# Expert tiles that gather their own rows and add to the output, token lists from one-hot products, and an input loaded in a small and a large part

**Profile.** One profiled execution on the slowest core, in us unless ns is written; L12 is line 12 of the kernel. 1 busy time (PEld: TensorE's weight loads), 2 busy tenths in 40 slices (PEclk: granted clock), 3 DMA queues, 4 the chain that ended last, 5 costly groups with the idle time before them and its releaser, 6 DMA issues. The chain is left out here.

```text
span 3238.3 us, 49887 instructions
## 1 busy us (share of the span) xinstructions
PE 2707.3 (84%) x15652; PEld 1846.4 (57%) x15653; DVE 1524.2 (47%) x3191; ACT 1168.4 (36%) x4437; POOL 842.2 (26%) x921
## 2 busy tenths in 40 slices
PE   2889879989889979999999988989881599999980
PEld 1555544545468867777777664444460366666650
DVE  3555656666643334454444556777752122222213
ACT  0444436565642224433333435656540011111110
POOL 1343433333322202221112222323225200000017
PEclk9889889999999989999999999999975799999995
DMA  7000000000000010000000003000031100100005
GB/s 270 1 0 0 0 20 11 19 11 17 3 1 0 0 30 1 0 0 0 0 0 0 0 3 140 7 15 7 7 105 68 55 32 29 32 32 32 32 27 152
DMA packets 71644, 93.83 MB, mean 29 GB/s; under 512 B 15905, under 2 KB 59553, under 8 KB 71073
## 3 DMA queue, kind: packets, MB, share of 16 engines
q1 hardware_dynamic: 59808, 58.47, 5.6%
q0 software_dynamic: 11776, 34.62, 3.0%
HBM read 61.60 MB, written 31.46 MB: 29 GB/s over the span
## 5 line engine op out<-in xcount | busy, mean ns | idle before, releaser
L635 ACT ACTIVATE l1a_probs<-l1a_score,l1a_negmax 128x144 f32<-128x144 f32 x512 | 187.2, 383 | 337.0 <-DVE l1a_negmax L768 337.0
L1343 PE MATMUL tile_h<-moe_w,tile_rowsT 128*128 x576 | 268.2, 609 | 2.3 <-DVE tile_rowsT L1409 0.6
L1397 ACT ACTIVATE tile_hid<-tile_h 128x512 f32<-128x512 f32 x144 | 86.0, 597 | 504.0 <-PE tile_h L1343 504.0
L1365 PE MATMUL tile_y<-moe_w,tile_hidT 128*128 x1152 | 260.5, 379 | 0.6 <-DVE tile_hidT L1417 0.6
L1365 PEld LDWEIGHTS tile_y<-moe_w,tile_hidT 128*128 128x128 f32 x1152 | 219.0, 190 | 60.6 <-issue 34.8
L1423 DVE COPY tile_res<-tile_y 128x256 f32<-128x256 f32 x72 | 30.6, 425 | 449.4 <-PE tile_y L1365 449.4
L635 ACT ACTIVATE l0x_probs<-l0x_score,l0x_negmax 128x128 f32<-128x128 f32 x512 | 180.5, 375 | 91.7 <-DVE l0x_negmax L768 91.5
L635 ACT ACTIVATE l1x_probs<-l1x_score,l1x_negmax 128x128 f32<-128x128 f32 x512 | 180.5, 374 | 91.7 <-DVE l1x_negmax L768 91.7
L387 POOL TENSOR_TENSOR l1x_probs<-l1x_probs,l1x_rinv 128x512 f32<-128x512 f32 x128 | 133.1, 1040 | 300.0 <-DVE l1x_rinv L782 300.0
L387 POOL TENSOR_TENSOR l0x_probs<-l0x_probs,l0x_rinv 128x512 f32<-128x512 f32 x128 | 132.4, 1040 | 282.6 <-DVE l0x_rinv L784 282.6
L385 POOL TENSOR_TENSOR l1a_mem_probs<-l1a_probs,l1a_rinv 128x64 f32<-128x64 f32 x128 | 37.4, 292 | 616.4 <-DVE l1a_rinv L784 616.1
(11 more groups left out here) (287 smaller groups left out, 6713.7 us busy)
## 6 DMA issues: line engine op xcount, KB each, us to landing
moe_rows_in<-zero SPq DMA_DIRECT2D x9, 1024.0 KB, 10.6
tile_rows<-moe_rows_in SPq DMA_DIRECT2D x72, 128.0 KB, 2.0
moe_rows_out<-tile_res POOLq DMA_DIRECT2D x72, 128.0 KB, 2.2
moe_w<-in_moe_w POOLq DMA_DIRECT2D x8, 1024.0 KB, 15.2
moe_w<-in_moe_w SPq DMA_DIRECT2D x8, 1024.0 KB, 12.2
x_res<-in_x SPq DMA_DIRECT2D x2, 2048.0 KB, 11.3
l0x_ctx<-in_ctx SPq DMA_DIRECT2D x8, 512.0 KB, 3.6
l1x_ctx<-in_ctx SPq DMA_DIRECT2D x8, 512.0 KB, 3.5
```

The lines of the kernel that those rows point to most:

```text
L635: nc.scalar.activation(probs[:, s % held, n, :], score[s % ring][:, n, 0:keys], ACT.Exp, bias=negmax[:, s % held, n:n + 1], accum_out=rsum ...
L1343: mm = nc.tensor.matmul(h_ps[half][:], rowsT[:, k % 2, c, :], w1[:, c, bass.ds(e * HID + half * 512, 512)], start=(c == 0), stop=(c == DC ...
L1365: mm = nc.tensor.matmul(y_ps[:], hidT[:, f, :], w2[:, f, bass.ds(e * D, D)], start=(f == 0), stop=(f == FC - 1))
L1397: nc.scalar.activation(hid[:, half * 512:(half + 1) * 512], h_ps[half][:], ACT.Silu).then_inc(h_ready, 1)
```

**Timings so far.**

- median of three runs: 3238.21 us
- profiled execution: its time, its span: 3240.04 us, 3238.3 us
- busy: PE, DVE, ACT, POOL: 2707.3, 1524.2, 1168.4, 842.2 us
- chain that ended last: POOL 1%, DMA 1% (the fetches of the last block)
- 0 to 54 us: PE 0.00 us busy, DVE 14.02, 364 GB/s
- 54 to 86 us: PE 22.91 us busy
- 2460 to 2540 us: PE 0.00 us busy, POOL 58.00
- 2620 to 3120 us: PE 498.77 us busy, granted clock 1.00
- 3120 to 3238 us: PE 22.01 us busy, POOL 62.78
- POOL, elementwise, 128x64 and 128x512: 292 ns and 1040 ns each
- page: tile hidden layer, output layer on PE: 268.2 and 260.5 us for 72 tiles

**Computes.**

```python
def _layernorm(x, axis=-1, eps=1e-05):
    m = jnp.mean(x, axis=axis, keepdims=True)
    v = jnp.var(x, axis=axis, keepdims=True)
    return (x - m) / jnp.sqrt(v + eps)
...
    def _L1_ffn_ref(hidden_states, router_w, w1, w2, expert_scale):
        B, S, D, F_DIM, E, TOPK = (2, 256, 256, 1024, 8, 2)
        b, s, d = hidden_states.shape
        xf = hidden_states.reshape(-1, d)
        logits = xf @ router_w.T
        probs = jax.nn.softmax(logits, axis=-1)
        top_w, top_idx = jax.lax.top_k(probs, TOPK)
        top_w = jax.nn.softmax(top_w, axis=-1)
        combine = jnp.sum(jax.nn.one_hot(top_idx, E, dtype=xf.dtype) * top_w[..., None], axis=1)
        h = jax.nn.silu(jnp.einsum('td,efd->tef', xf, w1))
        y = jnp.einsum('tef,edf->ted', h, w2)
        y = y * expert_scale[None, :, None]
        out = jnp.einsum('te,ted->td', combine, y)
        return out.reshape(b, s, d)
    x = x + _L0_attn_ref(_layernorm(x, axis=-1), L0_attn_ln_g, L0_attn_ln_b, L0_attn_w_qkv, L0_attn_w_out)
    x = x + _L0_xattn_ref(ctx_1024, ctx_1024, _layernorm(x, axis=-1), mask_Bx1x1xS2_if1, L0_xattn_Wv, L0_xattn_Wk, L0_xattn_Wq, L0_xattn_Wo, L0_xattn_bo)
    x = x + _L0_ffn_ref(_layernorm(x, axis=-1), L0_ffn_w_gate, L0_ffn_w_up, L0_ffn_w_down)
    x = x + _L1_attn_ref(_layernorm(x, axis=-1), L1_attn_gamma, L1_attn_w_qkv, L1_attn_w_out, L1_attn_pm_k, L1_attn_pm_v)
    x = x + _L1_xattn_ref(_layernorm(x, axis=-1), ctx_1024, ctx_1024, mask_BxSxS2_bf0, L1_xattn_W_Q, L1_xattn_W_K, L1_xattn_W_V, L1_xattn_W_O)
    x = x + _L1_ffn_ref(_layernorm(x, axis=-1), L1_ffn_router_w, L1_ffn_w1, L1_ffn_w2, L1_ffn_expert_scale)
    return x
```

**Modification.** The start block loads the first four windows of x, then the weights of the first attention stage, then the other 28 windows; it takes the statistics of four windows. Those of the other 28 are taken inside the attention stage, on VectorE between the normalisation of the first group and its further work. The expert input buffer and its zeros are gone. The router writes one table in DRAM with the normalised rows and, behind each row, its eight expert weights (1,056 bytes a row). For each of the 64 (window, choice) pairs VectorE makes a 128x128 one-hot of the place within a tile, GpSimd a 128x72 one-hot of the tile times the token number, and TensorE sums their products: the result lists, for each tile, the token of each of its 128 places. Every tile gathers its rows with an indirect transfer, is weighed as it is copied from PSUM, and goes out by an indirect transfer that adds to the output rows, which x was stored to at the start of the router block. Empty places go to one extra window of the output. The last block is gone.

```diff
+def attention_block(nc, core, name, kind, heads, dh, w, loads, scale, beside=None, rest=None):
...
         @block.sync
         def _(sp):
+            if rest is not None:
+                rest.load(sp)
...
                 queries(0)
+                if rest is not None:
+                    rest.scalar(act)
...
             def first():
                 normalise_windows(0)
+                if rest is not None:
+                    rest.vector(dve)
...
+class Rest:
+
+
+    def __init__(self, nc, core, begin, x_loaded, start_loads):
+        self.nc, self.core, self.begin, self.x_loaded, self.load = nc, core, begin, x_loaded, start_loads
+
+    def vector(self, dve):
+        dve.wait_ge(self.x_loaded, 16)
+        with dve.Fori(self.begin, WINDOWS) as b:
+            self.nc.vector.bn_stats(self.core.raw[:, bass.ds(b, 1), :], self.core.x[:, bass.ds(b, 1), :]).then_inc(self.core.counted, 1)
+        dve.wait_ge(self.core.counted, WINDOWS)
+        statistics_vector(self.nc, self.core, dve, 1, 1e-5, slice(self.begin, WINDOWS))
+
+    def scalar(self, act):
+        statistics_scalar(self.nc, self.core, act, 1, slice(self.begin, WINDOWS))
...
+ROW = D + EXPERTS
+LIST_BUFS = 3
...
-        rows_in = w["rows_in"]
-        rows_out = nc.dram_tensor("moe_rows_out", [SLOTS, D], F32, kind="Internal").ap()
+        table = nc.dram_tensor("moe_table", [WINDOWS * P, ROW], F32, kind="Internal").ap()
+        sums = out.rearrange("b p d -> (b p) d")
...
+        take, put = sb("take", [P, TILES], U32), sb("put", [P, TILES], U32)
+        chosen = sb("chosen", [P, TILES, EXPERTS])
+        out_set = sem("out_set")
...
             @block.sync
             def _(sp):
+                sp.dma_start(out[0:WINDOWS].rearrange("b p d -> p b d"), core.x[:]).then_inc(out_set, 16)
+                sp.dma_start(out[WINDOWS], core.x[:, 0, :]).then_inc(out_set, 16)
                 w2_loads.start(sp)
+                sp.wait_ge(table_ready, 1)
+                sp.dma_start(table.rearrange("(b p) d -> p b d", p=P), xn[:]).then_inc(table_set, 16)
+                sp.wait_ge(table_set, 16)
 
             @block.gpsimd
             def _(pool):
-                zeros.wait(pool)
-                pool.wait_ge(slots_ready, TOPK)
-                for b in range(WINDOWS):
-                    for k in range(TOPK):
-                        pool.indirect_dma_start(rows_in, bass.IndirectOffsetOnAxis(slot_u[k][:, b:b + 1], 0), xn[:, b, :], None).then_inc(scattered, 16)
-                pool.wait_ge(scattered, 16 * WINDOWS * TOPK)
+                loads.wait(pool)
+                pool.wait_ge(places_ready, 1)
+                for n in range(WINDOWS * TOPK):
+                    b, k = divmod(n, TOPK)
+                    if n >= LIST_BUFS:
+                        pool.wait_ge(list_added, n - LIST_BUFS + 1)
+                    nc.gpsimd.tensor_scalar(is_tile[:, n % LIST_BUFS, :], w["tile_no"][:, 0:TILES], place[:, 1, k, b:b + 1], w["token"][:, b:b + 1],
+                                            ALU.is_equal, ALU.mult).then_inc(is_tile_ready, 1)
...
+                for n in range(WINDOWS * TOPK):
+                    pe.wait_ge(is_place_ready, n + 1)
+                    pe.wait_ge(is_tile_ready, n + 1)
+                    nc.tensor.matmul(list_ps[:], is_place[:, n % LIST_BUFS, :], is_tile[:, n % LIST_BUFS, :], start=(n == 0),
+                                     stop=(n == WINDOWS * TOPK - 1)).then_inc(list_added, 1)
...
+                share = xn[:, :, D:ROW]
+                dve.wait_ge(step, done)
+                v.tensor_tensor(t8[:], hot1, wide(gate[0]), ALU.mult)
+                v.tensor_tensor(share, hot2, wide(gate[1]), ALU.mult).then_inc(step, 1)
+                dve.wait_ge(step, done + 1)
+                v.tensor_tensor(share, share, t8[:], ALU.add).then_inc(step, 1)
+                dve.wait_ge(step, done + 2)
+                v.tensor_tensor(share, share, w["scale"][:].unsqueeze(1).broadcast_to(shape), ALU.mult).then_inc(table_ready, 1)
...
+                v.tensor_scalar(place_i[:, 0, :, :], slot_i, P - 1, None, ALU.bitwise_and)
+                v.tensor_scalar(place_i[:, 1, :, :], slot_i, P.bit_length() - 1, None, ALU.arith_shift_right).then_inc(step, 1)
+                done += 1
+                dve.wait_ge(step, done)
+                v.tensor_copy(place, place_i).then_inc(places_ready, 1)
+                dve.wait_ge(places_ready, 1)
+                for n in range(WINDOWS * TOPK):
+                    b, k = divmod(n, TOPK)
+                    if n >= LIST_BUFS:
+                        dve.wait_ge(list_added, n - LIST_BUFS + 1)
+                    v.tensor_scalar(is_place[:, n % LIST_BUFS, :], w["tile_no"][:], place[:, 0, k, b:b + 1], None, ALU.is_equal).then_inc(is_place_ready, 1)
 
                 tiles8 = [P, TILES, EXPERTS]
...
+                dve.wait_ge(list_added, WINDOWS * TOPK)
+                v.tensor_scalar(empty, list_ps[:], 0.0, w["spare"][:], ALU.is_equal, ALU.mult)
+                v.tensor_scalar(listed, list_ps[:], -1.0, None, ALU.add).then_inc(step, 1)
+                dve.wait_ge(step, done + 5)
+                v.tensor_scalar(take[:], listed, 0.0, None, ALU.max)
+                v.tensor_tensor(put[:], listed, empty, ALU.add)
...
-
-            @block.sync
-            def _(sp):
-                def load_rows(i, k):
-                    sp.dma_start(rows[:, k, :].unsqueeze(1), in_t[bass.ds(2 * i + k, 1), :, :].rearrange("t p d -> p t d")).then_inc(loaded[k], 16)
-
-                for k in range(2):
-                    load_rows(0, k)
-                with sp.Fori(1, PAIRS) as i:
-                    for k in range(2):
-                        sp.wait_ge(rT_ready, 2 * i + k - 1)
-                        load_rows(i, k)
 
             @block.gpsimd
             def _(pool):
-                with pool.Fori(0, PAIRS) as i:
-                    for k in range(2):
-                        pool.wait_ge(y_ready, 2 * i + k + 1)
-                        pool.dma_start(out_t[bass.ds(2 * i + k, 1), :, :].rearrange("t p d -> p t d"), res[:, k, :].unsqueeze(1)).then_inc(stored[k], 16)
+                def gather(t):
+                    if t >= 2:
+                        pool.wait_ge(rT_ready, t - 1)
+                    pool.indirect_dma_start(rows[:, t % 2, :], None, table, bass.IndirectOffsetOnAxis(take[:, t:t + 1], 0)).then_inc(loaded[t % 2], 16)
+
+                gather(0)
+                gather(1)
+                pool.wait_ge(out_set, 32)
+                for t in range(TILES):
+                    if t + 2 < TILES:
+                        gather(t + 2)
+                    pool.wait_ge(y_ready, t + 1)
+                    if t:
+                        pool.wait_ge(stored[(t - 1) % 2], 16 * ((t - 1) // 2 + 1))
+                    pool.indirect_dma_start(sums, bass.IndirectOffsetOnAxis(put[:, t:t + 1], 0), res[:, t % 2, :], None, compute_op=ALU.add).then_inc(stored[t % 2], 16)
                 for k in range(2):
                     pool.wait_ge(stored[k], 16 * PAIRS)
...
                 def copy_rows(i, k):
                     dve.wait_ge(rT_full, 2 * i + k + 1)
+                    at = bass.ds(2 * i + k, 1)
+                    nc.vector.tensor_tensor(picked[:, k % 2:k % 2 + 1, :], rows[:, k % 2:k % 2 + 1, D:ROW], chosen[:, at, :], ALU.mult).then_inc(picked_ready, 1)
+                    dve.wait_ge(picked_ready, 2 * i + k + 1)
+                    nc.vector.tensor_reduce(share[:, k % 2:k % 2 + 1], picked[:, k % 2:k % 2 + 1, :], AX.X, ALU.add).then_inc(share_ready, 1)
                     nc.vector.tensor_copy(rowsT[:, k % 2, :, :], rT_ps[:]).then_inc(rT_ready, 1)
...
-                    nc.vector.tensor_copy(res[:, k, :], y_ps[:]).then_inc(y_ready, 1)
+                    dve.wait_ge(share_ready, 2 * i + k + 1)
+                    nc.vector.tensor_scalar(res[:, k, :], y_ps[:], share[:, k:k + 1], None, ALU.mult).then_inc(y_ready, 1)
...
-        gather = ExitStack()
-        with gather:
...
-            @block.gpsimd
-            def _(pool):
-                for b in range(WINDOWS):
-                    if b >= depth:
-                        pool.wait_ge(summed, TOPK * (b - depth + 1))
-                    for k in range(TOPK):
-                        pool.indirect_dma_start(got[k][b % depth][:], None, rows_out, bass.IndirectOffsetOnAxis(slot_u[k][:, b:b + 1], 0)).then_inc(fetched[b % depth], 16)
-
-            @block.vector
-            def _(dve):
-                for b in range(WINDOWS):
-                    dve.wait_ge(fetched[b % depth], 16 * TOPK * (b // depth + 1))
-                    for k in range(TOPK):
-                        if k:
-                            dve.wait_ge(summed, TOPK * b + k)
-                        ins = nc.vector.scalar_tensor_tensor(core.x[:, b, :], got[k][b % depth][:], gate[k][:, b:b + 1], core.x[:, b, :], ALU.mult, ALU.add)
-                        ins.then_inc(summed, 1)
-
-            @block.sync
-            def _(sp):
```

(129 more changed lines are left out.)

48 lines of the change are left out of this document (23 added, 25 removed).

**After the run.** The edit saved 4.3% of the run time.

The changed kernel takes 3097.22 us, the median of four runs (3094.36 to 3103.24); the kernel before took 3236.76 us beside it. The ratio is 0.9571, with a 95% interval of 0.9553 to 0.9588: 139.5 us less.

The account below looks back on a forecast made before the run. The prediction took TensorE as the bound in the 72 expert tiles (498.77 of 500 us busy) and gains where it idles: 3238 - 34 - 42 - 89 = 3073 us. It predicted 3074 us, 8 times in 10 between 3052 and 3105.

Parts of the forecast that it names:

- the three places of the gain: Where TensorE stands idle: start about 34 us sooner, token lists about 42 us back, tail after the last result 89 us less.
- The end: From the last result's copy to the end of the span: one adding scatter and block end remain, about 6 us; 89 less.
- The way to the first tile: From slots to first tile, 90.8 us before: 64 rounds (42 us) plus 6 us replace the scatters; about 42 us back.
- The estimate of 0.65 us a round: Token-list rounds: GpSimd's 128x72 operation about 0.3 us, with waits 0.65 us a round, 42 us for 64 rounds.
- The start: Start to first attention scores: VectorE turns queries from about 37 us, scores begin near 51, about 34 us sooner.
- The tiles: The 72 expert tiles, with two indirect transfers a tile on GpSimd: no change expected.
- The two points on the transfers: Expert tiles: GpSimd issues two indirect transfers a tile, and the gather has a tile's 8.2 us to land; no change.
- the forecast's way to a slower kernel: Expert tiles: serial adding scatters land in over 8.2 us; at 10.8 a tile 187 us more, about 3260; slower: 0.04.

**Why the prediction was right, and where it missed.**

Forecast were 3074 us, with a range of 3052 to 3105; measured were 3097.2. The direction and the three places of the gain were right. One step failed: that the expert tiles would not change. They became 25.6 us longer, about the whole distance of 23.2 us from the forecast; the other steps missed by 1.6 to 3.4 us each, in both directions.

**The main cause.** The kernel got 139.5 us faster because three stretches in which TensorE stood idle, behind transfers that the SP engine or GpSimd issued one after the other, went away or shrank, while its own work stayed. In the profiled executions the end gave 86.5 us, the way to the first tile 45.4, the start 32.4; the tiles gave 25.6 back. The other 7.1 us lie in the stages between, where runs of one and the same code differ by as much.

**The end: 89 us forecast, 86.5 found.** With the output path of before put back in the changed kernel (plain stores, and at the end 64 fetches of result rows and their sums), it took 3181.2 us, 83.9 more. The 64 fetches, issued one after the other by GpSimd 1.25 us apart, are 80 us of this. To add each tile to the output while TensorE works on the next takes their place. What remains behind the last result is 9.15 us, where the forecast had 6.

**The way to the first tile: 42 us forecast, 45.4 found.** Before, this is the pace of 64 scatters at 1.265 us: with 32 of them left out the kernel before took 3192.7 us, 45.5 less, and the stretch was 43.0 us shorter. Now it is the pace of the 64 rounds in which VectorE and GpSimd make one-hot tables and TensorE multiplies them into token lists: with 32 rounds left out the stretch fell by 18.1 us in the profile, the time by 10.2 (the tiles became 4.4 us longer, for which the runs give no reason). The estimate of 0.65 us a round was near the 0.59 measured by luck. It was made of 0.3 us for GpSimd and as much waiting; in fact GpSimd's 128x72 comparison with two per-partition operands takes 593 ns at the median and runs without a gap. TensorE's half of the rounds runs without a gap as well (36.66 us for 63 of them), at a granted clock of 0.50, the lower of its two levels, so the runs don't tell which of the two sets the pace.

**The start: 34 us forecast, 32.4 found.** VectorE took the other windows' statistics from 22.7 to 36.4 us and turned the first queries from 38.9; 37 was forecast. Nearly all of the gain belongs to the zeros that are no longer written: with the old order of loads and statistics but without the zeros, the first attention scores began at 56.3 us, 29.3 sooner than in the kernel before. To load the first group ahead of all else moved them by only 3.1 us more (2.3 to 2.5 against the other runs with this start). With the old order and no zeros the kernel took 3102.3 us, 5.1 more than the changed one, but the two intervals overlap. In the timeline the other 28 windows' statistics still stand on VectorE ahead of the first scores; that this is why the split load gives so little was not tried.

**The tiles: no change forecast, 25.6 us lost.** This is the step that failed. The prediction looked at GpSimd's two transfers and at the time that a gather has to land, and expected TensorE to stay busy without a gap. The two points on the transfers held: TensorE waited for a gather only at the first tile, an adding scatter landed in 3.8 us (the forecast's way to a slower kernel needed over 8.2), and without the additions the kernel took 3095.5 us, no different. What the prediction passed over is VectorE. Between two tiles TensorE has ten transposes, 1.2 us from the first one to the hidden layer, to cover VectorE's copy of the result and its copy of the turned rows. Before, the second copy ended just in time: TensorE started the hidden layer 0.25 us after it, without idle time. The change puts two operations on 8 numbers a partition ahead of it, 0.27 us from the start of the first to the start of the copy, and makes the copy of the result 59 ns longer. TensorE's work took the same time (528.3 us for both layers, 528.7 before), yet it stood idle 26.0 us for that copy. With the two operations behind the copy the kernel took 3077.4 us, 19.8 less, a tile took 8.315 us in place of 8.577 (8.217 before), and the wait fell to 0.8 us. So 18.6 of the 25.6 us are the order of these operations. The other 7.0 are not separated between the longer copy of the result and idle time that nothing in the profile ends. That this run comes within 3.4 us of the forecast is in part luck: 7.0 us of the tiles' loss are still in it.

The Trainium skill, "VectorE: DVE Perf Modes", section "The TRN2 errata — SBUF-src ops pay a fixed extra latency per instruction", says that a VectorE operation on SBUF pays a fixed cost however few elements it has, with a measured fixed term of about 150 cycles at 0.96 GHz. An estimate from it for 8 numbers is (8 + 150) / 0.96 = 165 ns; the trace is close to it, with 157 and 161 ns, while the copy of 256 numbers takes 415. The Trainium skill's "DMA: Bandwidth & Descriptors", section "SWDGE vs HWDGE vs iDMA", says that a transfer that accumulates can only be issued from GpSimd; the runs don't test that, they show what it costs GpSimd here, 1.59 us a tile.

**The stages between: nothing forecast, 7.1 us found.** No run shows that they come from the change. The fourth stage took 785.6 us before and 781.9 after, but 782.2 to 785.8 in the five other kernels with the code of the changed one there. The second stage took 448.2 us before and 445.9 after, but 446.0 to 449.3 in those five, none of which writes the zeros. From the first scores to the router the two profiled executions differ by 6.5 us, and the six kernels with the changed code there, the changed kernel among them, by up to 6.8 from one another. What makes one execution differ from another is open.

**What to carry to other kernels.**

A chain of indirect transfers that one engine issues back to back cost its issue time times its count here (64 scatters of 1.265 us, 64 fetches of 1.25 us); move it under the matmuls, one transfer per tile. "TensorE is 99% busy" says nothing of slack on the engines that feed it: look at one tile's timeline for the gap between the feeding copy and the matmul that waits for it, and put every new small operation behind that copy. In the kernel before, the start block ended at 53.6 us, right behind the issue of nine large stores of zeros (until 53.2), and without them at 25.5; so leave such a fill out, or look in the timeline for a place where no block waits for its issue.

**What the runs showed that I had not expected.**

- A GpSimd comparison and product on 128x72 with two per-partition operands takes 593 ns at the median, twice the 292 ns of its two-tensor operation on 128x64.
- An indirect store that adds holds GpSimd 1588 ns and lands in 3.8 us; without the addition it is 987 ns and 2.4 us.
- VectorE's copy of a 128x256 result out of PSUM takes 425 ns, and 484 ns when it multiplies by a per-partition number.
- Over the same code, the 2300 us from the first scores to the router differ by up to 6.8 us between runs, more than some of the effects in this document.
- The steps from tile to tile alternate, and most repeat to 0.01 us (8.52 and 8.68 us in the changed kernel, 8.19 and 8.28 before). With half of the lists' rounds left out the longer one became 8.78 us, for which the runs give no reason.
